# A vision-transformer block on one core: patch products before position products, bias products among fillers, every other attention step reversed on TensorE

**Profile.** The page is one execution under the profiler, slowest core; times in us unless marked ns, Lnnn a source line. Parts: engine busy times, 40 slices in busy tenths (PEclk is TensorE's granted clock), DMA queues, the critical chain, the costliest instruction groups (busy, mean ns, idle before and its releaser), DMA issues.

```text
span 196.6 us, 6697 instructions
## 1 busy us (share of the span) xinstructions
PE 176.9 (90%) x2512; PEld 141.9 (72%) x2512; DVE 111.9 (57%) x389; ACT 106.3 (54%) x406; POOL 86.0 (44%) x107
## 2 busy tenths in 40 slices
PE   7999599769998898979786599999999999999995
PEld 5899488536676676566675425888888888888974
DVE  6001854785445447656657586058999995638215
ACT  2002672497957757674742310167777777777610
POOL 8910400065658567486673732000445527654300
PEclk9999999999999999999999559799999999999999
DMA  6991002829999999993011225666576666662252
GB/s 200 354 260 43 0 3 93 148 61 249 214 213 216 360 424 427 418 424 121 0 58 34 72 68 156 178 211 172 155 174 164 164 165 165 168 147 28 35 200 93
DMA packets 19127, 33.58 MB, mean 171 GB/s; under 512 B 1788, under 2 KB 14846, under 8 KB 18072
## 3 DMA queue, kind: packets, MB, share of 16 engines
q1 hardware_dynamic: 16152, 30.26, 51.9%
q0 software_dynamic: 2192, 2.02, 6.3%
q10 hardware_dynamic: 752, 0.89, 1.3%
HBM read 24.52 MB, written 8.62 MB: 169 GB/s over the span
## 4 chain that ended last, share of the span: by engine, by line
PE 68%; issue 10%; DVE 9%; ACT 6%; POOL 4%; DVEq 0%; ACTq 0%; POOLq 0%
PE ps L1445 13%; PE ps L1427 10%; PE ps L1434 6%; PE ps L1301 4%; ACT Eb L681 3%; PE ps L1236 3%; PE ps L1284 3%; POOL Eb L573 3%; PE ps L1376 3%; PE ps L1399 2%; DVE mx L869 2%; PE ps L1255 2%; PE ps L1151 2%; PE ps L1156 2%; PE ps L1208 2%
## 5 line engine op out<-in xcount | busy, mean ns | idle before, releaser
L624 POOL DMA_INDIRECT sums<-mid,slot_row x11 | 21.0, 1907 | 36.1 <-DVE mid L1062 34.9
L573 POOL TENSOR_TENSOR Eb<-Eb,rs 128x400 f32<-128x400 f32 (+2 forms) x23 | 20.2, 879 | 35.3 <-DVE rs L896 35.1
L781 ACT ACTIVATE mid<-ps,b1s 128x64 f32<-128x64 f32 x156 | 33.3, 354 | 1.7 <-PE ps L1434 1.7
L1447 PE MATMUL ps<-vrep,mid 128*64 128x192 f32 x156 | 28.1, 330 | 0.0
L1445 PE MATMUL ps<-early,mid 128*64 x156 | 28.1, 330 | 0.0
L1445 PEld LDWEIGHTS ps<-early,mid 128*64 128x64 f32 x156 | 20.3, 137 | 4.8 <-issue 2.3
L681 ACT ACTIVATE Eb<-ps,mx 128x100 f32<-128x100 f32 (+1 forms) x60 | 19.8, 344 | 5.9 <-DVE mx L869 3.0
L869 DVE TENSOR_REDUCE mx<-ps 128x4 f32<-128x400 f32 (+2 forms) x23 | 13.4, 583 | 16.0 <-PE ps L1236 9.7
L1447 PEld LDWEIGHTS ps<-vrep,mid 128*64 128x64 f32 x156 | 20.3, 137 | 0.0
L1062 DVE TENSOR_SCALAR mid<-ps,mid 128x192 f32<-128x192 f32 x13 | 5.4, 416 | 14.6 <-PE ps L1447 13.1
L1241 PE MATMUL ps<-pT,q 128*128 128x400 f32 (+3 forms) x40 | 13.3, 439 | 0.0
(11 more groups left out here) (223 smaller groups left out, 424.2 us busy)
## 6 DMA issues: line engine op xcount, KB each, us to landing
early<-in_w SPq DMA_DIRECT2D x8, 1152.0 KB, 15.8
slots_in<-zero SPq DMA_DIRECT2D x1, 3977.0 KB, 22.8
q<-in_w SPq DMA_DIRECT2D x5, 576.0 KB, 3.6
pT<-in_patches SPq DMA_DIRECT2D x6, 392.0 KB, 5.8
aT<-in_w SPq DMA_DIRECT2D x4, 576.0 KB
a1T<-in_w SPq DMA_DIRECT2D x4, 576.0 KB
sums<-zero SPq DMA_DIRECT2D x1, 1152.0 KB, 24.7
mid<-slots_in SPq DMA_DIRECT2D x22, 48.5 KB, 2.2
```

The costliest lines, as they stand in the source:

```text
L573: pool.tensor_tensor(e, e, rs[0:m, i % NE_, 0:nh, None].broadcast_to([m, nh, w]), ALU.mult).then_inc(s_pr, 1)
L624: pool.indirect_dma_start(out=sums, out_offset=bass.IndirectOffsetOnAxis(ap=slot_row[:, b:b + 1], axis=0), in_=ysb[:, b % 3, :], in_offset ...
L781: act.activation(hT[:, b % 2, f, HP * k:HP * k + HP], ps[:, 2 * (b % 2) + f // 3, c:c + HP], ACT.Gelu_apprx_tanh, bias=b1s[:, f, 2 * b + k ...
L1447: two = pe.matmul(ps[HP:P, 4 + b % 2, 0:D], hT[:, b % 2, f, HP:P], W2B[:, b % 2, f, :], start=(f == 0), stop=(f == FM - 1))
```

**Timings so far.**

- median of 3 runs: 196.71 us (195.99 to 197.2)
- profiled execution, its own time: 198.39 us
- its span: 196.6 us
- TensorE matmul busy: 176.9 us (90%)
- VectorE, ScalarE, GpSimd busy: 111.9, 106.3, 86.0 us
- chain that ended last: PE 68%, issue 10%, DVE 9%, ACT 6%, POOL 4%
- patch embedding on TensorE: 1.5 to 19.8 us
- attention units: 37 to 101 us
- last tiles, routing: 101 to 117 us
- fillers and bias products: 117.0 to 123.7 us
- expert blocks: 123.7 to 196.6 us

**Reference program.**

```python
h = patches(x) @ W + b + pos_emb                    # 16 images, 36 patches of 768 -> 192
h = concatenate([cls_tok, h], axis=1)               # 37 tokens an image, 592 in all
h = h + attn(layernorm(h))                          # 12 heads of 16, float32
#   a     = softmax(q k^T) v                        # within an image
#   a1    = softmax(q mk^T) mv                      # over 100 memory slots
#   alpha = sigmoid([a, a1] @ w_alpha + b_alpha)
#   out   = (alpha * a + (1 - alpha) * a1) @ w_proj + b_proj
h = h + ffn(layernorm(h))
#   top 2 of 8 experts: gelu(x @ w1[e] + b1[e]) @ w2[e] + b2[e], weighted by the gate
#   plus a spectral term: two recurrences along the 37 tokens of each image, clipped, @ out_w
```

**Change tried.** At the start, one more warm-up matmul runs; the patch products come first and open the sums, and the position products (48 rows), with their load, come after three chunks of patches. The heads products of most units run five steps after their scores, and not four, with four buffers of copied probabilities in the place of three; the last five units keep their steps. In odd steps TensorE takes heads, transposes, scores, in this order. Before the expert blocks the seven fillers and the six bias products are mixed, and the waits for the biases stand ahead of the fillers. The tile of spectral features lies in the buffer of values, and GpSimd fills it after attention.

```diff
@@ -121,7 +121,7 @@
         mx = sb("mx", [P, NE_, NH])
         sm = sb("sm", [P, NE_, NH])
         rs = sb("rs", [P, NE_, NH])
-        NPT = 3
+        NPT = 4
         PTs = sb("PTs", [P, NPT, 512])
         aT = sb("aT", [P, 2, N])
         a1T = sb("a1T", [P, 2, N])
@@ -177,7 +177,7 @@
         ft = after_attention(B, 2 * S).rearrange("p (a n) -> p a n", n=S)
 
         R = E + 3
-        feats = sb("feats", [R, N])
+        feats = vrep[0:R, :, :].rearrange("p b n -> p (b n)")[:, 2 * FM * D:2 * FM * D + N]
         ow = sb("ow", [R, D])
         bk = sb("bk", [R, D])
         W1 = early[:, 0:E * FW].rearrange("p (e f) -> p e f", e=E)
@@ -337,11 +337,12 @@
         DVE_BANK, ACT_BANK = [0, 1, 5], [2, 3, 4]
         O_BANK = {"self": 6, "mem": 7}
 
-        LAG_PROBS, LAG_HEADS = 3, 4
+        LAG_PROBS, LAG_HEADS = 3, 5
         PROBS = [i + LAG_PROBS for i in range(NU)]
         HEADS = [i + LAG_HEADS for i in range(NU)]
         PROBS[-1] = PROBS[-2]
-        HEADS[-1] = HEADS[-2]
+        for k in range(1, 6):
+            HEADS[-k] = PROBS[-k] + 1
 
         LAST_UNIT = [max(i for i in range(NU) if UNITS[i][:1] + UNITS[i][1:2] == ("mem", t)
                          or i in SELF and 2 * S * UNITS[i][1] < P * t + ROWS[t]) for t in range(T)]
@@ -436,8 +437,9 @@
 
         @block.sync
         def _(sp):
-            sp.dma_start(sel[:, :], places).then_inc(s_pos, 16)
             for c in range(CK):
+                if c == 2:
+                    sp.dma_start(sel[:, :], places).then_inc(s_pos, 16)
                 sp.dma_start(pT[:, c, :], patches[c]).then_inc(s_x[c], 16)
             sp.dma_start(cst[:, :], consts).then_inc(s_cst, 16)
 
@@ -547,8 +549,6 @@
             pool.wait_ge(s_set, filled("fT"))
             fill(vrep[HP:P, :, :], 0.0)
             pool.wait_ge(s_set, filled("vrep"))
-            fill(feats[:, :], 1.0)
-            pool.wait_ge(s_set, filled("feats"))
 
             def rstd_of(t0, t1, n):
 
@@ -612,6 +612,8 @@
                         if i == RANK[t] + 1 + k:
                             scatter(t, k)
 
+            pool.wait_ge(s_o, NU)
+            fill(feats[:, :], 1.0)
             pool.wait_ge(s_vrc, 2)
             for r, v in enumerate((vrow, vrev)):
                 pool.dma_start(ar[B * r:B * r + B, :], v[:, :].rearrange("p (b s) -> p b s", b=B)).then_inc(s_ar, 16)
@@ -966,7 +968,7 @@
             dve.tensor_copy(trib[:, :], const("before"))
             dve.tensor_scalar(regb[:, :], const("iota"), 5.0, None, ALU.mult)
 
-            dve.wait_ge(s_set, len(FILLS))
+            dve.wait_ge(s_set, filled("vrep"))
             for i in range(STEPS):
 
                 if i < NU:
@@ -1142,18 +1144,19 @@
         @block.tensor
         def _(pe):
             pe.wait_ge(s_warm, 1)
-            for _ in range(2):
+            for _ in range(3):
                 pe.matmul(ps[:, 2, 0:2 * P], PTs[:, 0, 0:P], PTs[:, 0, 0:2 * P], start=True, stop=True)
 
-            pe.wait_ge(s_pos, 16)
-            for t in range(T):
-                m = ROWS[t]
-                pe.matmul(ps[0:m, 3 + t, 0:D], sel[:, P * t:P * t + m], sel[:, N:N + D], start=True, stop=False)
             for c in range(CK):
+                if c == 3:
+                    pe.wait_ge(s_pos, 16)
+                    for t in range(T):
+                        m = ROWS[t]
+                        pe.matmul(ps[0:m, 3 + t, 0:D], sel[:, P * t:P * t + m], sel[:, N:N + D], start=False, stop=False)
                 pe.wait_ge(s_x[c], 16)
                 for t in range(T):
                     m = ROWS[t]
-                    ins = pe.matmul(ps[0:m, 3 + t, 0:D], pT[:, c, P * t:P * t + m], pT[:, c, N:N + D], start=False, stop=(c == CK - 1))
+                    ins = pe.matmul(ps[0:m, 3 + t, 0:D], pT[:, c, P * t:P * t + m], pT[:, c, N:N + D], start=(c == 0), stop=(c == CK - 1))
                     if c == CK - 1:
                         ins.then_inc(s_tok, 1)
                 if c == CK - 2:
@@ -1344,15 +1347,23 @@
                             ins = pe.matmul(o[:, E:2 * E], oneb[:, :], oh[:, k, r, :], start=(k == 0 and r == 0), stop=(k == 1 and r == T - 1))
                 ins.then_inc(s_dbf, 1)
 
+            def heads_of_step(i):
+                for j in range(NU):
+                    if i == HEADS[j]:
+                        heads(j)
+
             for i in range(STEPS):
-                if i < NU:
+                if i % 2 == 0 and i < NU:
                     scores(i)
+                if i % 2 == 1:
+                    heads_of_step(i)
                 for j in range(NU):
                     if i == PROBS[j]:
                         transposes(j)
-                for j in range(NU):
-                    if i == HEADS[j]:
-                        heads(j)
+                if i % 2 == 1 and i < NU:
+                    scores(i)
+                if i % 2 == 0:
+                    heads_of_step(i)
                 for t in range(T):
                     if i == BLEND[t]:
                         blend(t)
@@ -1372,14 +1383,15 @@
             ins.then_inc(s_vr, 1)
 
             pe.wait_ge(s_abr, len(act_use))
-            for _ in range(7):
-                pe.matmul(ps[:, 2, 0:3 * P], ident, cst[:, 0:3 * P], start=True, stop=True)
-
             pe.wait_ge(s_b1, 16)
             pe.wait_ge(s_blk, 1)
-            for f in range(FM):
-                ins = pe.matmul(ps[:, 7, NHB * f:NHB * f + NHB], b1r[:, P * f:P * f + P], blk[:, :], start=True, stop=True)
-            ins.then_inc(s_b1p, 1)
+            for part, n in enumerate((3, 2, 2)):
+                for _ in range(n):
+                    pe.matmul(ps[:, 2, 0:3 * P], ident, cst[:, 0:3 * P], start=True, stop=True)
+                for f in range(3 * part, min(3 * part + 3, FM)):
+                    ins = pe.matmul(ps[:, 7, NHB * f:NHB * f + NHB], b1r[:, P * f:P * f + P], blk[:, :], start=True, stop=True)
+                    if f == FM - 1:
+                        ins.then_inc(s_b1p, 1)
 
             def turn_shares():
```

**After the run.** The edit cost 4.0% of the run time.

| | before | after |
|---|---|---|
| median of 5 runs | 197.2 us (195.99 to 198.69) | 208.09 us (203.79 to 209.58) |
| profiled execution, its own time | 198.39 us | 208.09 us |
| its span | 196.6 us | 206.3 us |
| TensorE matmul busy | 176.9 us | 178.4 us |

Three of the five executions after, the profiled one among them, took over 1.5% longer than the fastest, and the ratio of 1.040 (95% interval 1.025 to 1.056) leaves them out. The kernel is slower by 4%, against a forecast of 193.8 us.

The account below looks back on a forecast made before the run. The prediction took TensorE to bound the kernel nearly throughout, busy 176.9 of 196.6 us. Gains at the start, in the bias products and in attention summed as 196.7 - 1.2 - 1.2 - 0.5 = 193.8 us, range 191.3 to 196.2.

Parts of the forecast that it names:

- Patch products first reach the fast clock sooner: Start: third warm-up and whole 128-row products at once bring the fast level from 5 to 8 us; gain about 1.2 us.
- Mixing bias products with fillers keeps the clock up: Before the expert blocks: bias products between fillers keep TensorE busy, where the granted clock fell to 0.65; gain 1.2 us.
- The marks of the blocks, forecast to be there in time: Before the fillers: the marks TensorE now awaits first are there at 116.6 us, before it starts at 117.0.
- The pipeline fills later: Start of attention: score unit 3 now waits behind the first transposes, costing 1 to 2 us.
- A longer lag of the heads removes much of the 4.6 us wait: Attention: heads wait 4.6 us in all for ACT's copies of probabilities; one step more should remove much of it.
- In reversed steps the slack shrinks to about 2 us plus blend work: Attention, odd steps: scores come last and ACT takes exponentials (1.17 us) before the copy; attention's net gain 0.5 us.
- The strongest way to the other side: Attention: scores behind GpSimd-delayed transposes stretch eleven step pairs by 0.4 us each, ending near 198.5 us; chance of slower 0.10.

**Why the prediction was wrong.**

The main cause: every other attention step put TensorE's scores last, while ScalarE's list for that step still began with the exponentials of those scores. ScalarE's copies of finished probabilities and heads stood behind them, and TensorE waited for the copies; its mean granted clock in attention was 0.91 instead of 1.00. From the first scores to the last heads the kernel went from 63.9 to 77.3 us in the profiled executions. The whole change took 208.09 us, against 197.2 for the kernel before. With only the reversal taken out of it, it took 196.35 us, and with the reversal kept and ScalarE and VectorE reordered to match, 196.83 us, both against 198.76 for the kernel before in the same comparison. With ScalarE alone reordered it took 199.15 us (197.0 to 203.35), and with VectorE alone 203.07, both against 197.2.

Point by point:

- *Patch products first reach the fast clock sooner, between 5 and 8 us instead of 10.4; gain 1.2 us.* Right, and the gain was larger. The first thirty records of work took 6.71 us (0.22 us each), where before the first twenty took 6.86; the first scores came 1.8 us earlier. The fast level came at about 7.6 us. The forecast had read 10.4 us for the kernel before from a mean over 7.20 us; the records show about 12.3, so more of them had been slow than it counted.
- *Mixing bias products with fillers keeps the clock up, gain 1.2 us.* Right: the granted clock stayed at 1.00 from 128.2 to 139.8 us, and first block to second block took 1.5 us less. The marks of the blocks, forecast to be there in time, held the start of the fillers by some 0.6 us. With only the edits outside attention the kernel was faster by 1.6% (0.9 to 2.4%), which agrees with the 2.4 us (1.2%) forecast for both.
- *The pipeline fills later, 1 to 2 us.* Borne out: TensorE was busy for 3.24 us of the first 5.70, where before it was busy for 4.19. In the profile of the change the clock then fell to 0.68. With ScalarE and VectorE reordered TensorE was busy for 3.25 us there and no fall followed.
- *A longer lag of the heads removes much of the 4.6 us wait.* With the longer lag and the order of before, heads no longer waited for copies of probabilities. Other waits took their place (1.6 us of heads for copies of earlier heads, 1.8 us before a blend, 2.1 us before the next normalised tile's transposes), and the time cannot be told from that without the lag: 196.35 and 194.97 us, ratios to before 0.980 and 0.984.
- *In reversed steps the slack shrinks to about 2 us plus blend work; net gain of attention 0.5 us.* This is the step that failed. It followed only the copies of probabilities, which heads need two steps later. ScalarE's copy of a tile's heads stands in the same list, and the very next step's heads need the buffer that it empties. In one such place TensorE had 1.3 us of other work against 3.1 us from the end of the scores (56.39) to the heads (59.47). Waits for copies of heads are the largest of the change, 5.3 us; those of heads and blends for copies of probabilities are 3.8 us. No run moved the copies of heads alone, so their share rests on the trace.
- *The strongest way to the other side: eleven reversed steps stretched by 0.4 us each.* The loop of scores, maxima, exponentials and copies was the right one, given as the less likely case and three times too small: 13.4 us over eleven pairs of steps is 1.2 us each. Its start was not: transposes waited for GpSimd's divides for 2.7 us in all, against 1.5 before. Of the 13.4 us, 7.7 are idle time and 5.7 the same products at a lower clock, a blend taking 3.51 us where another took 1.92; the low clock stood in no term for attention.

VectorE's list has the same fault: a unit's exponentials ended at 86.86 us, but its sums began at 90.36, behind maxima of the next unit that waited for scores until 89.87. The Trainium skill, page "TensorE: Matmul & The Clock Gate", section "Architectural detail: the array is 16× 32×32, not 1× 128×128", says that "ACT/DVE are strict FIFO"; the trace agrees with those 3.5 us. Of all waits that of the maxima for scores grew the most, from 16.0 to 32.2 us, and yet it was not the main cause: with VectorE alone reordered it fell to 17.6 us and the kernel still took 203.07 us.

**What to carry to other kernels.**

When the order of one engine's work in a pipelined step is turned, walk down the list of every other engine for that step: whatever stands first there and now comes last in the step holds up all that is ready behind it. Count each consumer of what is held up, and take the nearest one, here the copy of heads that the next step needed and not the copy that was needed two steps later. Where TensorE is near its limit, a new wait can cost more than its length, as here 7.7 us of waits came with 5.7 us at a lower clock.

**What the runs showed of the hardware.**

The new waits came with a lower clock inside one stage: the same 620 or so matmul records of attention were busy for 56.1 us at a mean granted clock of 1.00, 57.8 to 58.5 us at 0.95, 61.5 to 61.9 us at 0.91 and 69.5 us at 0.83, as the stretch grew from 63.9 to 91.6 us. The sum of idle time does not settle the clock: with ScalarE and VectorE reordered TensorE was idle for 7.5 us of this stretch and had 0.95, before for 7.7 us and had 1.00.

The clock also fell behind work without a gap. Before, fillers and then twelve records of 8-row bias products (1.45 us in the chain) kept TensorE busy from 117.0 to 123.7 us; then came two transposes, a wait of 0.47 us, and a first block at 0.65. With the same products among 128-row fillers the same wait of 0.47 us followed and the first block was granted 1.00. Its first 48 hidden records took 1.40 us in the profiles of all seven kernels with the mixed order, against 2.56 before.

At the start the granted clock is printed as 1.00 in both profiles, yet the records of first products took 0.35 us each until about 12.3 us before and about 7.6 us after, and 0.18 us each from there.
